# Graph layers on one core: padding gathers of 16 rows, node store in pieces of 64 partitions, index columns kept on the chip

**Trace summary.** How to read it: one execution, slowest core, us unless ns; L and a number is a source line. 1 busy time by engine, 2 the same in 40 slices (tenths; PEclk the granted TensorE clock), 3 DMA queues, 4 the chain that set the end, 5 groups by cost and what they waited for, 6 DMA issues and landing times. The chain is left out here.

```text
span 11081.4 us, 162542 instructions
## 1 busy us (share of the span) xinstructions
PE 7020.0 (63%) x25019; PEld 4159.5 (38%) x25019; DVE 6217.4 (56%) x9707; ACT 3962.7 (36%) x7639; POOL 7464.0 (67%) x7215
## 2 busy tenths in 40 slices
PE   6813344566767676767676767635778887775544
PEld 2412222343444454545454545423334343232222
DVE  7813488787444444444444444435764444556786
ACT  0101122455333333333333333303544343555554
POOL 5747687565767676767676767676657676654565
PEclk9955566777766667767676667656879999997666
DMA  6665677777222222222222222336767776664222
GB/s 97 116 63 118 136 218 212 208 234 207 75 70 77 70 77 70 78 70 77 70 77 70 78 69 77 84 92 162 213 194 226 206 228 211 215 227 142 101 93 74
DMA packets 1226912, 1435.48 MB, mean 130 GB/s; under 512 B 603828, under 2 KB 850978, under 8 KB 1226719
## 3 DMA queue, kind: packets, MB, share of 16 engines
q1 hardware_dynamic: 721567, 949.06, 29.3%
q0 software_dynamic: 230464, 233.91, 11.2%
q10 hardware_dynamic: 274800, 251.76, 7.5%
HBM read 904.37 MB, written 561.04 MB: 132 GB/s over the span
## 5 line engine op out<-in xcount | busy, mean ns | idle before, releaser
L844 POOL DMA_INDIRECT G<-tab,I x3600 | 3452.9, 959 | 1366.2 <-issue 1077.8
L877 DVE TENSOR_TENSOR_SCAN ST<-K,ST,psT 64x512 f32<-64x512 bf16 x900 | 1144.1, 1271 | 570.7 <-PE psT L926 509.3
L926 PE MATMUL psT<-ident,M 128*64 128x128 f32 x3600 | 791.2, 380 | 842.9 <-issue 754.9
L1230 POOL DMA_INDIRECT G<-tab,idx_src_gl x800 | 975.5, 1219 | 369.5 <-issue 249.2
L1630 POOL DMA_INDIRECT G<-tab,idx_src_gf x800 | 786.7, 983 | 463.2 <-issue 243.4
L926 PEld LDWEIGHTS psT<-ident,M 128*64 128x64 f32 x3600 | 522.5, 153 | 1085.6 <-issue 993.2
L1240 POOL DMA_INDIRECT out_y<-SR,IO x400 | 552.9, 1382 | 414.2 <-issue 367.1
L859 DVE TENSOR_TENSOR M<-G,a_src 128x256 f32<-128x256 f32 x900 | 358.5, 425 | 837.7 <-DMA G<-tab,I 824.0
L1818 DVE TENSOR_TENSOR_SCAN ST<-KW,ST,psG 64x512 f32<-64x512 bf16 (+1 forms) x300 | 384.8, 1283 | 612.0 <-ACT psG L1743 566.5
L933 PE MATMUL psB<-ident,ST 64*128 64x64 f32 x3600 | 638.0, 311 | 56.6 <-issue 56.6
L933 PEld LDWEIGHTS psB<-ident,ST 64*128 64x128 f32 x3600 | 497.6, 209 | 441.3 <-issue 441.3
(11 more groups left out here) (261 smaller groups left out, 16594.7 us busy)
## 6 DMA issues: line engine op xcount, KB each, us to landing
tab<-SR ACTq DMA_DIRECT2D x550, 256.0 KB
X<-state_X SPq DMA_DIRECT2D x200, 512.0 KB, 6.5
TOT<-totT SPq DMA_DIRECT2D x300, 256.0 KB, 5.2
state_X<-XO SPq DMA_DIRECT2D x150, 512.0 KB
K<-maskF SPq DMA_DIRECT2D x450, 128.0 KB, 2.9
G<-tab,I POOLq DMA_INDIRECT x3600
tab<-SR SPq DMA_DIRECT2D x200, 256.0 KB
XS<-state_X SPq DMA_DIRECT2D x100, 512.0 KB
```

The source lines that it names most:

```text
L844: nc.gpsimd.indirect_dma_start(out=G[:, u, q, :], out_offset=None, in_=tin[:, :], in_offset=bass.IndirectOffsetOnAxis(ap=I[:, u, q:q + 1], ...
L877: nc.vector.tensor_tensor_scan(out=ST[:, u, h * HALF:(h + 1) * HALF], data0=K[:, u, h * HALF:(h + 1) * HALF], data1=psT[h][0:D, :], initia ...
L926: last = nc.tensor.transpose(psT[h][0:D, :].rearrange("f (p j) -> f j p", j=QJ)[:, j, :], M[:, h * QJ + j, :], ident[:])
L1230: nc.gpsimd.indirect_dma_start(out=G[:, u, q, D:P], out_offset=None, in_=tab[tab_in][:, :], in_offset=bass.IndirectOffsetOnAxis(ap=idx_all ...
```

**Old kernel.**

| what | value |
| --- | --- |
| time, median of 3 runs | 11076.29 us (11075.61 to 11082.15) |
| profiled execution, own time | 11083.18 us |
| its span, granted TensorE clock | 11081.4 us, 0.732 |
| GpSimd busy | 7464.0 us (67%) |
| TensorE busy | 7020.0 us (63%) |
| VectorE busy | 6217.4 us (56%) |
| ScalarE busy | 3962.7 us (36%) |
| gathers of the stage after the node store (L619), written out one by one | 400, 379.0 us busy, 134.7 us idle of kind "issue" |
| first block of a propagation pass: eighth gather begins, VectorE begins | 3304.88 us, 3307.52 us |
| same border: barrier passed and first index load leaves the sync queue | 3293.38 us |
| first gather of stage gcn1 (R, padding block first), first turn on TensorE | 1300.87 us, 1322.16 us |
| last gathers of the stage after the node store: VectorE's wait for them | 13.02 us, until 1282.86 us |

**Reference program.**

```python
edge_index = jnp.stack([src, dst])
x = _layernorm(x + _L0_gnn_ref(x, edge_index, W1, b1, W2, b2))          # two GCN convolutions
x = _layernorm(x + _L1_gnn_ref(x, src, dst))                            # ten propagation rounds
x = _layernorm(x + _L2_gnn_ref(x, edge_index, edge_attr_16, ...))       # three message passing layers
x = _layernorm(x + _L3_gnn_ref(x, ..., src, dst))                       # attention over incoming edges

def _L1_gnn_ref(features, src, dst):
    ...
    for _ in range(10):
        msg = (h * norm_src[:, None])[src]
        agg = jax.ops.segment_sum(msg, dst, num_segments=n)
        h = 0.9 * (agg * norm_dst[:, None]) + 0.1 * h0
```

**Change tried.** It does five things. (1) The node figures are stored in four pieces of 128 partitions, two of 64 and one of 4, instead of four of 128 and two of 68. (2) In every stage that gathers, the eight gathers of the padding block fetch 16 rows each instead of 128; the other rows of the tile keep what they held (in the R step pass the tile is zeroed first). (3) In the nine propagation passes the tile `I` and its loads are gone, the gathers read `idx_src_gl` on the chip, and the hardware loop of 50 blocks (two per turn) is written out. (4) x is copied in 40 pieces of 2496 rows and one of 160 instead of 40 of 2500. (5) In the step passes the first gather waits for VectorE's first memsets.

```diff
--- before.py
+++ after.py
@@ -31,6 +31,13 @@
 QJ = HALF // P
 NS = -(-N_EDGES // (2 * SUP)) * 2
 EP = NS * SUP
+FULL = -(-N_EDGES // SUP)
+FEW = 16
+
+
+def rows_of(n):
+    return FEW if n >= FULL else P
+
 NQ = EP // P
 LO = 512
 HI = -(-N_NODES // LO)
@@ -363,8 +370,11 @@
                                      dst_pad[k:k + EP].rearrange("(s p j) -> p s j", p=P, j=QJ)).then_inc(nexts_in, 16)
                     sp.dma_start(idx_src[:].rearrange("p (s j) -> p s j", j=QJ), listing(src_pad)).then_inc(src_listed, 16)
                     early = HT + 2
-                    pieces = [(0, part) for part in range(4)] + [(1, part) for part in range(2)]
-                    assert 2 * (NS // 2 - early) == len(pieces)
+                    quarter = LO // 4
+                    pieces = [[(0, P, i * quarter, quarter)] for i in range(4)] + \
+                             [[(P, 64, i * 2 * quarter, 2 * quarter)] for i in range(2)]
+                    pieces[0].append((P + 64, HI - P - 64, 0, LO))
+                    assert 2 * (NS // 2 - early) == len(pieces) and HI > P + 64
                     with sp.Fori(1, early) as t:
                         loads(t)
                     sp.wait_ge(masks_ok, 1)
@@ -372,17 +382,17 @@
                     sp.dma_start(mask_dram["R"][:, :], msk[:, 1, :]).then_inc(stored, 16)
                     sp.wait_ge(table_ok, 1)
                     sp.wait_ge(roots, 1)
-                    for i, (b, part) in enumerate(pieces):
+                    for i, piece in enumerate(pieces):
                         loads_of(early + i // 2, i % 2)
-                        parts, width = min(P, HI - b * P), LO // (4 if b == 0 else 2)
-                        some = slice(part * width, (part + 1) * width)
-                        sp.dma_start(node_table[b * P * LO:(b * P + parts) * LO, 0:NF]
-                                     .rearrange("(p l) f -> p l f", l=LO)[:, some, :],
-                                     ntab[0:parts, b * LO:(b + 1) * LO, :][:, some, :]).then_inc(stored, 16)
+                        for r0, parts, l0, width in piece:
+                            b, p0 = r0 // P, r0 % P
+                            sp.dma_start(node_table[r0 * LO:(r0 + parts) * LO, 0:NF]
+                                         .rearrange("(p l) f -> p l f", l=LO)[:, l0:l0 + width, :],
+                                         ntab[p0:p0 + parts, b * LO + l0:b * LO + l0 + width, :]).then_inc(stored, 16)
                     sp.wait_ge(rows_ok, 1)
                     sp.dma_start(rows["dis_d"][:, :], degs[:, 0, :]).then_inc(stored, 16)
                     sp.dma_start(rows["ndst_d"][:, :], degs[:, 1, :]).then_inc(stored, 16)
-                    sp.wait_ge(stored, 160)
+                    sp.wait_ge(stored, 16 * (len(pieces) + 5))
                     sp.wait_ge(src_listed, 16)
 
                 @block.gpsimd
@@ -395,10 +405,11 @@
                         for u in range(2):
                             c = (2 * t + u) * (2 * QJ)
                             hold(pool, (S["flipped"], freed2(t, u, 1)))
+                            r = rows_of(2 * t + u)
                             for q in range(2 * QJ):
                                 nc.gpsimd.indirect_dma_start(
-                                    out=G[:, u, q, 0:D], out_offset=None, in_=x[:, :],
-                                    in_offset=bass.IndirectOffsetOnAxis(ap=idx_dst[:, c + q:c + q + 1], axis=0),
+                                    out=G[0:r, u, q, 0:D], out_offset=None, in_=x[:, :],
+                                    in_offset=bass.IndirectOffsetOnAxis(ap=idx_dst[0:r, c + q:c + q + 1], axis=0),
                                 ).then_inc(S["got"][u], 16)
 
                 @block.tensor
@@ -453,8 +464,8 @@
 
                 @block.scalar
                 def _(act):
-                    XR = N_NODES // (2 * HT)
-                    assert N_NODES % (2 * HT) == 0
+                    XR = N_NODES // (2 * HT) // 16 * 16
+                    rest = slice(2 * HT * XR, N_NODES)
 
                     def out_of_bank(t, copying):
                         for u in range(2):
@@ -471,6 +482,7 @@
                                 some = bass.DynSlice(t * (2 * XR) + u * XR, XR)
                                 act.dma_start(node_table[some, NF:NF + D], x[some, :]).then_inc(S["xcopied"][u], 16)
 
+                    act.dma_start(node_table[rest, NF:NF + D], x[rest, :]).then_inc(S["xcopied"][0], 16)
                     with act.Fori(0, HT) as t:
                         out_of_bank(t, True)
                     act.wait_ge(sums_ok, 1)
@@ -480,7 +492,7 @@
                     with act.Fori(HT, NS // 2) as t:
                         out_of_bank(t, False)
                     for u in range(2):
-                        act.wait_ge(S["xcopied"][u], kept_at(HT))
+                        act.wait_ge(S["xcopied"][u], kept_at(HT) + (16 if u == 0 else 0))
                         act.wait_ge(S["kept"][u], kept_at(NS // 2))
                         act.wait_ge(S["attr_kept"][u], kept_at(NS // 2))
 
@@ -615,10 +627,11 @@
                         for u in range(2):
                             c = (2 * t + u) * (2 * QJ)
                             hold(pool, (S["copied"], 2 * t + u - 1 + CREDIT), (S["flipped"], freed2(t, u, 1)))
+                            r = rows_of(2 * t + u)
                             for q in range(2 * QJ):
                                 nc.gpsimd.indirect_dma_start(
-                                    out=GX[:, u, q, 0:NF + D], out_offset=None, in_=node_table[:, :],
-                                    in_offset=bass.IndirectOffsetOnAxis(ap=idx_src[:, c + q:c + q + 1], axis=0),
+                                    out=GX[0:r, u, q, 0:NF + D], out_offset=None, in_=node_table[:, :],
+                                    in_offset=bass.IndirectOffsetOnAxis(ap=idx_src[0:r, c + q:c + q + 1], axis=0),
                                 ).then_inc(S["got"][u], 16)
 
                 def sup_rows(v, n):
@@ -763,9 +776,8 @@
 
         def appnp_pass(B_res, t_in, t_out, first_unit, n_units, keepT=None):
             with stage(["scaled", "added", "flipped", "scanned", "back", "read", "front", "rear"],
-                       ["idx", "got", "mask", "xin"], ["kept", "nkept"] + (["keptT"] if keepT is not None else [])
+                       ["got", "mask", "xin"], ["kept", "nkept"] + (["keptT"] if keepT is not None else [])
                        ) as (block, S, sbt, pst):
-                I = sbt("I", [P, 2, 2 * QJ], i32)
                 G = sbt("G", [P, 2, 2 * QJ, D])
                 M = sbt("M", [P, 2 * QJ, D])
                 K = sbt("K", [D, 2, SUP], bf16)
@@ -811,9 +823,6 @@
                     def edge_loads(t):
                         for u in range(2):
 
-                            hold(sp, (S["scaled"], freed2(t, u, 1)))
-                            sp.dma_start(I[:, u, :], idx_src_gl[:, bass.DynSlice((2 * t + u) * 2 * QJ, 2 * QJ)]
-                                         ).then_inc(S["idx"][u], 16)
                             hold(sp, (S["scanned"], freed2(t, u, 1)))
                             sp.dma_start(K[:, u, :], spread(mask_dram["F"], 2 * t + u, D)).then_inc(S["mask"][u], 16)
 
@@ -837,13 +846,15 @@
 
                 @block.gpsimd
                 def _(pool):
-                    with pool.Fori(0, NS // 2) as t:
+                    for t in range(NS // 2):
                         for u in range(2):
-                            hold(pool, (S["idx"][u], t * 16 + 16), (S["scaled"], freed2(t, u, 1)))
+                            c = (2 * t + u) * (2 * QJ)
+                            hold(pool, (S["scaled"], freed2(t, u, 1)))
+                            r = rows_of(2 * t + u)
                             for q in range(2 * QJ):
                                 nc.gpsimd.indirect_dma_start(
-                                    out=G[:, u, q, :], out_offset=None, in_=tin[:, :],
-                                    in_offset=bass.IndirectOffsetOnAxis(ap=I[:, u, q:q + 1], axis=0),
+                                    out=G[0:r, u, q, :], out_offset=None, in_=tin[:, :],
+                                    in_offset=bass.IndirectOffsetOnAxis(ap=idx_src_gl[0:r, c + q:c + q + 1], axis=0),
                                 ).then_inc(S["got"][u], 16)
 
                 @block.vector
@@ -1225,11 +1236,12 @@
                         for t in range(NS // 2):
                             for u in range(2):
                                 c = order(direction, t, u) * (2 * QJ)
+                                r = rows_of(order(direction, t, u))
                                 hold(pool, (S["flipped"], freed2(t, u, 1) + 1))
                                 for q in range(2 * QJ):
                                     nc.gpsimd.indirect_dma_start(
-                                        out=G[:, u, q, D:P], out_offset=None, in_=tab[tab_in][:, :],
```

(12 more changed lines are left out.)

**Predicted.** It took the node store to pace the first stage's end and GpSimd to bound the propagation passes; 75 + 103 + 14 + 48 - 6 - 20 = 214 us, taken as 200, gave 10880 us, range 10800 to 10980.

**Outcome.** New time over old: 0.9837, so faster.

The changed kernel takes 10896.28 us (median of 4 runs, 10888.61 to 10902.77), the kernel before 11075.95 us (median of 4 runs): ratio 0.9837, 95% interval 0.982 to 0.9854, 180 us less. The profiled execution of the changed kernel has a span of 10901.0 us, that of before 11081.4 us.

The account below looks back on a forecast made before the run.

Parts of the forecast that it names:

- The node store: End of the first stage: two pieces of 68 partitions, 61 and 51 us, become about 15 each, less 7: 75 us.
- The late landing of the padding block: End of each propagation pass: 16 rows instead of 128 from one address land like an ordinary block, 5.6 us less.
- the nine passes: Nine propagation passes, bound by GpSimd: landing, index load and shorter gathers together save 11.4 us a pass, 103 in nine.
- the second stage: Stage after the node store, bound by gathers too: saves about 14 us.
- The shorter gathers: Propagation passes: the eight short gathers of the padding block may save 3 us more of GpSimd's time a pass.
- The border of the passes: Start of the next propagation pass: its first gather no longer waits for the index load, some 2.8 us less.
- the written out loop: Propagation passes: unrolled gathers cost 13 ns more each, 46 us over 3600; 20 us put in as a loss.
- The other six gathering passes: Six other passes, opened or closed by the padding block's late landing: about 8 us less each, 48 in all.
- the first memsets: Step passes: the first memsets cost some 6 us in three passes.

**Why the prediction was right, and where its terms were off.**

The forecast was 10880 us (10800 to 10980), faster by about 200 us; measured were 10896 us and 180 us less. Two causes make most of it: node stores of 68 partitions that moved their data at about a quarter of the rate of the others (about 70 us), and gathers of the padding block that fetched 128 rows of one address and landed late (about 91 us, by ratios whose intervals leave some 26 us open).

**The node store: right.** The prediction said that the two pieces of 68 partitions, 61 and 51 us of the sync queue's time, would become 15 each, less 7 for the extra piece of 4 partitions: 75 us. With the pieces of 68 put back into the changed kernel the stretch from the first node store to the end of the first stage is 166.1 us, with pieces of 64 it is 95.1 us: 71 us, and 70 us (0.63%) of the whole time. Put alone into the kernel before, the new pieces gave 70.4 us in that stretch and a ratio of 0.993 (0.9912 to 0.9949). A piece of 68 holds 1/16 more than one of 64 and held the queue 51 us against about 13: about four times as long. The Trainium skill, "DMA: Bandwidth & Descriptors", section "Why a DMA increments its semaphore by 16 and not by 1", says that a DMA uses the largest number of engines up to 16 that divides the size of the slowest dimension of both its access patterns, which by our estimate from that rule would be 4 for 68 and 16 for 64. The factor of four agrees with it; the number of engines itself is in no row here. So the runs show that the pieces of 68 are slow, and not why.

**The late landing of the padding block: right in its mechanism.** The prediction said that the padding rows all read one address, that VectorE therefore got the last block of a pass 7.3 us after the last gather's end, and that 16 rows would land as an ordinary block does, 5.6 us sooner. In the nine passes of the changed kernel it is 1.3 to 1.9 us, against 5.9 to 7.3 before, 45 us sooner in all; 6 of them are lost again, since from VectorE's start on that block to the end of the pass it is 12.2 us on average instead of 11.5. That the address and not the number of rows is the cause was an assumption; with 128 rows of many addresses the block landed 1.5 to 1.8 us after the gather, with 128 rows of one address 6.6 to 7.4 us, and the latter kernel was 77 us slower. With 128 rows of one address put back in every stage the kernel was slower by 0.82%, 91 us: 59 in the nine passes, about 11 at the end of the first stage, which the prediction did not count, 9 in the second stage, for whose gathers it had taken 14, and the rest in the other passes.

**The shorter gathers: too large.** The prediction took 3 us of GpSimd's time a pass for eight gathers of 16 rows; no row showed such a gather. They take 0.84 us where those of 128 rows take 0.94: 0.9 us a pass. Nearly all of a gather's time on GpSimd is fixed.

**The border of the passes: more than half lost again.** The prediction took 2.8 us a pass, 25 in nine, for the load of the indices that the first gather no longer waits for; 9 came. From the pass's first small store to the first gather it was 4.8 to 5.5 us at the eight borders between two passes before; at the five of them without a jump back of the outer loop it is 2.8 to 3.3 us now, but behind the three jump backs 5.7 to 5.9 us. There the barrier itself is passed about 2.7 us later, and that goes away when the gathers are a hardware loop again (2.3 us to ScalarE's start, against 5.1). So at the borders the written out program costs its time behind the three jump backs, about 1 us each net of the saving. The prediction had put 20 us against the written out loop, having worked out 13 ns more for each of 3600 gathers, 46 us; from the figures it went by (0.337 and 0.30 us of issue, 947 and 959 ns busy) it would be 26 ns, and 92 us. 49 blocks of gathers take about 500.5 us a pass in both kernels, so that step was wrong at either size. With the loop and its loads put back the nine passes take 17 us more, 9 of them at the borders; the whole times (0.9844 against 0.9837) can't tell it. The parts do not add up, either: with padding gathers of 128 rows of one address the same part gained nothing in the nine passes (4802.8 us with it, 4801.6 and 4804.8 in two executions without), though the borders were 9 us shorter there too, and why is in no row. The Trainium skill, "Runtime: NRT & Kernel Launch", section "Instruction fetch mechanics", says that a jump to code outside the window held on the engine waits for that code to be fetched; the delay behind the jump backs of the long program agrees with that, but that fetching is what held the barrier is in no row.

**The other six gathering passes: too large.** The prediction took 48 us for six passes whose end or beginning the padding block held open, less 6 for the first memsets; together they gained 18.8 us, 17.4 of them in the attend pass, where the cause is open. Of the passes that go backwards, and so begin with the padding block, gcn1 gained 6.3 us (it has 683.7 to 693.4 us in four executions with padding gathers of 16 rows, 692.9 to 695.3 in three with 128 rows of one address) and appnp_end 2.3. In appnp_end the first turn on TensorE starts 15.2 us after the first gather instead of 21.8, but the second turn 23.8 instead of 26.5: the second block's gathers are then the next wait. Of the passes that end with it, gcn2 gained little, since TensorE was behind anyway. In gcn2 of the kernel before, the padding block was turned right behind the block before it:

```profile
2722.16 1.94 PE L1266 MATMUL psT<-ident,G 128*128 128x128 f32 x8
2724.93 1.30 PE L1266 MATMUL psT<-ident,G 128*128 128x128 f32 x5 [0.83 <-issue]
```

The wait for the second is 0.83 us, of kind "issue", and the pass gained 0.9 us. The two update passes are 3 and 5 us longer; their first gathers start 2.5 and 3.0 us later after the stage's first store, as the prediction had it for the first memsets. Whether that reaches the end of the passes isn't shown: the two together have 1126.5 to 1135.7 us in six executions with the changed passes, 1124.7 and 1126.9 in two without.

**The total: in part luck.** The terms of the prediction's sum, 214 us, brought 154: 71 for the store, where 75 were taken; 57.5 for the nine passes, written out loop and all, where 83 were taken; 6.6 of 14 for the second stage; 18.8 of 42 for the six other passes. The other 26 us were in no term: 21 in the first stage beside the store and 6 in the last stage. Without them, and without the 17 us of the attend pass, the same mechanisms would have given about 137 us.

**What stays open.** In the profiled execution the first node store leaves 11.5 us earlier. Copying x in pieces of 2496 rows instead of 2500 is the likely cause, since the means of several executions are 9 us apart, but their ranges overlap. The attend pass is 17.4 us shorter. Two executions with that pass as before have 699.4 and 699.7 us, six with the changed pass 681.8 to 694.6, among them 686.7 us with padding gathers of 128 rows of one address; so the padding explains only part of it at most, and what the first gather's wait for VectorE has to do with it was not isolated.

**What to carry to other kernels.**

Look at how long the queue is held behind each store, by its number of partitions: a piece of 68 took four times as long here as pieces of 64 or 128 of nearly the same bytes, and a split into 64 and 4 gave that back. Give the padding of an index list many addresses, or gather less of it, since a last block that reads one address lands late just where nothing covers it. And price a late landing by the next wait behind it: in a pass where TensorE is behind, or where the next block's gathers come right after, most of the gain is gone.

**What the runs showed of the hardware that was not expected.**

- A gather of 16 rows keeps GpSimd 0.84 us, one of 128 rows 0.94 us.
- Eight gathers of 128 rows of one address landed 6.6 to 7.4 us after the last of them left GpSimd, the same with many addresses after 1.5 to 1.8 us.
- 400 gathers written out cost no more each than in a hardware loop (957 and 959 ns), but behind the jump back of an outer loop the barrier was passed after 5 us instead of 2.3.
